# A token tower on eight cores: key bias rows, order of the stacked sums, mix activations in PSUM, and an earlier second transpose

**Profiler page.** One profiled execution on the slowest core, in us unless ns is written; L12 is line 12 of the kernel. 1 busy time (PEld: TensorE's weight loads), 2 busy tenths in 40 slices (PEclk: granted clock), 3 DMA queues, 4 the chain that ended last, 5 costly groups with the idle time before them and its releaser, 6 DMA issues.

```text
span 87.1 us, 1237 instructions; the slowest of 8 cores (83.2 to 87.1 us)
## 1 busy us (share of the span) xinstructions
PE 74.2 (85%) x425; PEld 63.2 (73%) x425; DVE 53.4 (61%) x130; ACT 41.9 (48%) x84; POOL 39.2 (45%) x46
## 2 busy tenths in 40 slices
PE   0499999999799758969978932999999999999980
PEld 0378748999273317739867921999997998999970
DVE  3725984599999999296997299423463954400120
ACT  5006305909999995375763890333021187173000
POOL 3678660299799999306073987222011030000000
PEclk9999995699999999999999999579999999999999
DMA  0485056188992000000000000000000000010111
GB/s 1 64 178 182 9 124 234 26 239 178 298 307 93 2 0 0 0 0 4 0 0 0 8 0 0 0 0 0 0 0 0 0 0 11 0 45 0 45 45 45
DMA packets 2646, 4.66 MB, mean 53 GB/s; under 512 B 618, under 2 KB 1992, under 8 KB 2640
## 3 DMA queue, kind: packets, MB, share of 16 engines
q1 hardware_dynamic: 2416, 4.47, 18.9%
q0 software_dynamic: 224, 0.12, 0.6%
HBM read 4.48 MB, written 0.39 MB: 56 GB/s over the span
## 4 chain that ended last, share of the span: by engine, by line
PE 62%; DVE 16%; POOL 10%; issue 4%; ACT 2%; DMA 2%; DVEq 0%; POOLq 0%
PE ps_o L1012 11%; PE ps_t L953 6%; PE ps_t L1012 4%; PE ps_c L884 4%; PE ps_c L885 4%; PE ps_c L880 3%; PE ps_c L879 3%; PE ps_c L882 3%; POOL resid L310 3%; PE ps_o L904 3%; POOL ev L288 3%; DVE act_a L622 3%; DVE act_b L625 2%; DMA ids<-in_ids 2%; DVE stats L549 2%
## 5 line engine op out<-in xcount | busy, mean ns | idle before, releaser
L269 POOL TENSOR_TENSOR rstd<-var_arg,minus_half 128x2 f32<-128x2 f32 x7 | 5.2, 743 | 19.3 <-DVE var_arg L566 14.0
L953 PE MATMUL ps_t<-still 128*128 128x512 f32 x15 | 5.7, 531 | 3.4 <-DVE still L773 3.4
L1012 PE MATMUL ps_o<-vf_w,work 128*128 128x192 f32 x48 | 8.3, 326 | 0.0
L468 ACT ACTIVATE work<-ps_c,vecs 128x256 f32<-128x256 f32 x12 | 5.7, 474 | 4.7 <-PE ps_c L885 3.5
L466 ACT ACTIVATE work<-ps_c 128x256 f32<-128x256 f32 x12 | 4.3, 386 | 7.6 <-PE ps_c L885 5.5
L1012 PEld LDWEIGHTS ps_o<-vf_w,work 128*128 128x128 f32 x48 | 7.7, 190 | 0.0
L953 PEld LDWEIGHTS ps_t<-still 128*128 128x128 f32 x15 | 3.7, 264 | 4.9 <-DVE still L773 3.4
L318 POOL TENSOR_TENSOR work<-work 128x256 f32<-128x256 f32 x6 | 3.6, 615 | 4.0 <-ACT work L466 4.0
L330 POOL DMA_INDIRECT h<-in_table,rows x4 | 4.3, 1084 | 1.5 <-issue 1.5
L310 POOL TENSOR_SCALAR resid<-h,rstd,shift 128x192 f32<-128x192 f32 x4 | 4.8, 1210 | 0.0
L734 DVE TENSOR_TENSOR work<-work 128x256 f32<-128x256 f32 x6 | 2.4, 423 | 3.6 <-ACT work L466 3.5
(11 more groups left out here) (228 smaller groups left out, 245.1 us busy)
## 6 DMA issues: line engine op xcount, KB each, us to landing
raw_kf<-in_w_kf SPq DMA_DIRECT2D x1, 768.0 KB, 5.5
raw_in<-in_w_in SPq DMA_DIRECT2D x1, 768.0 KB, 7.9
vf_w<-in_w_vf SPq DMA_DIRECT2D x1, 576.0 KB, 10.3
out_w<-in_w_out SPq DMA_DIRECT2D x1, 576.0 KB, 11.3
raw_qkv<-in_w_qkv SPq DMA_DIRECT2D x1, 384.0 KB
out<-resid SPq DMA_DIRECT2D x4, 96.0 KB, 1.6
raw_qkv<-in_w_qkv SPq DMA_DIRECT2D x1, 320.0 KB
wo_w<-in_w_wo SPq DMA_DIRECT2D x1, 288.0 KB, 3.6
```

Of the source, the lines that this page charges most:

```text
L269: g.tensor_tensor(rstd[:, e, k, :], var_arg[:, e, k, :], minus_half[:], ALU.pow)\
L468: a.activation(hid[:, m, half(h)], bank[:, 0:HT], ACT.Gelu, bias=vecs[:, B_IN + m:B_IN + m + 1])\
L953: mm(bank, still[:, 0:P], still[:], start=True, stop=True)
L1012: ins = mm(o, hid[:, m, j * P:(j + 1) * P], w[:, m, :], start=(m == 0), stop=(m == NH - 1))
```

**Timings so far.**

- time, median of 3 runs: 88.61 us (87.85 to 88.92)
- profiled execution: its own time: 88.89 us
- its span, slowest core (core 1): 87.1 us, mean clock 0.961
- spans of cores 0 to 7: 86.5, 87.1, 85.7, 83.5, 83.2, 83.4, 83.7, 86.2 us
- busy share on core 1: PE 85%, VectorE 61%, ScalarE 48%, GpSimd 45%

**Computes.**

```python
h = table[ids]                                  # gather of rows
x = layernorm(h)
# attention: bidirectional WKV
n = ln(x, ln1_w, ln1_b)
k, v, sr = n @ Wk.T, n @ Wv.T, sigmoid(n @ Wr.T)
y = (ef*af + eb*ab + ec*v) / (ef*bf + eb*bb + ec)   # forward scan, backward scan, own token,
                                                    # each relative to the common maximum M
x = x + (sr * y) @ Wo.T
# channel mix
n = ln(x, ln2_w, ln2_b)
x = x + sigmoid(n @ Wr_f.T) * (square(relu(n @ Wk_f.T)) @ Wv_f.T)
h = h + x
h = h + gelu(layernorm(h) @ W_in.T + b_in) @ W_out
```

**Modification.** Six things change. (1) The key bias is copied out of PSUM on all 128 partitions instead of one, and multiplied with a 128x512 tile `pick` that is one in its first row and zero elsewhere, instead of a one-row product with `ones`; its copy on ScalarE stands behind the rest of the weight rounding. (2) Nine `keep_warm` matmuls at the start become eight, and two groups of three around the key bias are taken out. (3) VectorE's and GpSimd's order around the first layer norm changes: inverse roots first, the bias copy and the low part of the weights later, the residuals earlier. (4) The stacked sums (B) are weighed and added ahead of the G scans, with their numerator in another bank. (5) The shifted mix activations `full_a` and `full_b` lie in PSUM instead of SBUF. (6) The second mix transposes stand ahead of the last two chunks of the first half, with ScalarE's rounding after four of its six reads, and GpSimd squares ahead of the second residual.

```diff
         out_w = sb("out_w", [P, NH, C])
         bias_qkv = sb("bias_qkv", [P, 3])
         bias_half = sb("bias_half", [P, 3])
-        key_row, ones = sb("key_row", [1, 2 * P]), sb("ones", [1, T])
+        key_rows, pick = sb("key_rows", [P, 2 * P]), sb("pick", [P, T])
         ln1b_rep = sb("ln1b_rep", [P, 2, P])
         eps = sb("eps", [P, 1])
-        full_a, full_b = sb("full_a", [P, HT]), sb("full_b", [P, HT])
         minus_half = sb("minus_half", [P, 2])
 
 
...
         swap_bank, f_arg_bank, g_weight_bank, s_weight_bank = ps_o[:, 1], ps_c[:, 3], ps_c[:, 2], ps_c[:, 1]
         den_bank = {"B": ps_o[:, 0, 0:HT], "A0": ps_t[:, 0, 0:HT], "A1": ps_t[:, 0, HT:T]}
         den_both = ps_t[:, 0, :]
-        num_bank = {"B": ps_o[:, 1, 0:HT], "A0": ps_c[:, 3, 0:HT], "A1": ps_t[:, 1, 0:HT]}
+        num_bank = {"B": ps_c[:, 1, 0:HT], "A0": ps_c[:, 3, 0:HT], "A1": ps_t[:, 1, 0:HT]}
+
+        def full_banks(event):
+
+            return ps_o[:, 0, 0:HT], ps_t[:, 1, 0:HT] if event == "mix0" else ps_o[:, 1, 0:HT]
 
         def ring_bank(event):
             return ps_c[:, (RING_ORDER.index(event) + 1) % 4]
...
                     in_offset=bass.IndirectOffsetOnAxis(ap=rows[:, j:j + 1], axis=0),
                     bounds_check=VOCAB - 1, oob_is_err=False).then_inc(gathered[j], 16)
             inv_sqrt("qkv0", 1)
+            inv_sqrt("qkv1", 1)
+            pool.wait_ge(normed_ready, 2)
             pool.wait_ge(rest_high, 2)
             g.tensor_tensor(qkv_w[:, 1, OTHERS], raw_qkv[:, 0, OTHERS], qkv_w[:, 0, OTHERS].bitcast(F32),
                             ALU.subtract).then_inc(rest_low, 1)
-            inv_sqrt("qkv1", 1)
             inv_sqrt("qkv0", 0)
             inv_sqrt("qkv1", 0)
             first_shift(0)
             first_shift(1)
+            first_residual(0)
             low_part(kf_w, raw_kf, kf_high, kf_low, 0)
             low_part(kf_w, raw_kf, kf_high, kf_low, 1)
             weigh_values(0)
-            first_residual(0)
+            first_residual(1)
             weigh_centre(centre_a, "A_centre", vA, slice(0, T))
             weigh_values(2)
             weigh_state(0, st_den, "F_den")
             weigh_values(1)
             weigh_state(0, st_num, "F_num")
             weigh_centre(centre_s, "S_centre", vS, half(0))
-            first_residual(1)
             low_part(rf_w, raw_rf, rf_high, rf_low, 0)
             low_part(rf_w, raw_rf, rf_high, rf_low, 1)
             inv_sqrt("mix1")
+            square(0)
             second_residual(0)
             second_residual(1)
-            square(0)
             low_part(in_w, raw_in, in_high, in_low, 0)
             low_part(in_w, raw_in, in_high, in_low, 1)
             square(1)
...
             act.wait_ge(key_in, 16)
             for part in range(2):
                 a.activation(qkv_w[:, 2 * part, KEYS], raw_qkv[:, part, KEYS], ACT.Identity).then_inc(qkv_high, 1)
-            act.wait_ge(key_row_filled, 1)
-            a.activation(key_row[:], key_row_bank[0:1, 0:2 * P], ACT.Identity).then_inc(key_row_ready, 1)
             act.wait_ge(qkv_in, 16)
             rest_part(1)
             rest_part(0)
+            act.wait_ge(key_row_filled, 1)
+            a.activation(key_rows[:], key_row_bank[:, 0:2 * P], ACT.Identity).then_inc(key_row_ready, 1)
             act.wait_ge(ident_in, 16)
             a.activation(minus_eye[:], ident[:, 0:P], ACT.Identity, scale=-1.0).then_inc(minus_eye_ready, 1)
             round_high("qkv0")
...
             take(vS[low, :], "vrB", low, bias_qkv)
             take(vS[up, :], "vrB", low, bias_qkv, slice(None, None, -1))
             weights("F")
+            weights("S")
             decay_factors(1)
-            weights("S")
             weights("G")
             weights("S_centre")
             take(rB[low, :], "vrB", up, bias_half, half(0), func=ACT.Tanh, scale=0.5)
...
             inv_sqrt("mix0")
             a.preload_act_table_set("gelu_and_others")
             round_high("mix0")
-            for m in range(NH):
+            for m in range(4):
                 take_ring(f"kf0.{m}")
             round_high("mix1")
+            for m in range(4, NH):
+                take_ring(f"kf0.{m}")
             take_ring("gate0")
             high_part(in_w, raw_in, in_high, 1)
             for m in range(NH):
...
             def split_shifted(event):
 
                 e, (bank_a, bank_b), c = LN.index(event), ln_banks(event), half(int(event[-1]))
-                up = slice(64, P)
+                (full_a, full_b), up = full_banks(event), slice(64, P)
                 dve.wait_ge(t_filled, e + 1)
                 v.tensor_scalar(full_b[up, :], bank_b[up, c], vecs[up, LN2_W + 1:LN2_W + 2],
                                 vecs[up, LN2_B + 1:LN2_B + 2], ALU.mult, ALU.add).then_inc(full_ready, 1)
                 dve.wait_ge(high_ready, 2 * e + 1)
-                after(v.tensor_scalar(full_a[:], bank_a[:, c], vecs[:, LN2_W:LN2_W + 1], vecs[:, LN2_B:LN2_B + 1],
+                after(v.tensor_scalar(full_a, bank_a[:, c], vecs[:, LN2_W:LN2_W + 1], vecs[:, LN2_B:LN2_B + 1],
                                       ALU.mult, ALU.add))
-                v.tensor_tensor(act_a[:, 1, c], full_a[:], act_a[:, 0, c].bitcast(F32), ALU.subtract)\
+                v.tensor_tensor(act_a[:, 1, c], full_a, act_a[:, 0, c].bitcast(F32), ALU.subtract)\
                     .then_inc(low_ready, 1)
                 dve.wait_ge(high_ready, 2 * e + 2)
                 v.tensor_tensor(act_b[0:64, c], full_b[up, :], act_b[up, c].bitcast(F32), ALU.subtract)\
...
                 step(v.memset(st_den[:, s, first:first + 1], 0.0))
                 step(v.memset(st_num[:, s, first:first + 1], 0.0))
             v.memset(eps[:], EPS).then_inc(eps_ready, 1)
-            v.memset(ones[:], 1.0).then_inc(ones_ready, 1)
+            after(v.memset(pick[:], 0.0))
+            v.memset(pick[0:1, :], 1.0).then_inc(pick_ready, 1)
             dve.wait_ge(vecs_in, 16)
             v.tensor_scalar(wu[:], vecs[:, DECAY:DECAY + 4], 1.0 / T, None, ALU.mult).then_inc(wu_ready, 1)
             dve.wait_ge(wu_ready, 1)
...
             v.tensor_tensor(qkv_w[:, 3, OTHERS], raw_qkv[:, 1, OTHERS], qkv_w[:, 2, OTHERS].bitcast(F32),
                             ALU.subtract).then_inc(rest_low, 1)
             tile_mean("qkv1", 0, row_statistics("qkv1", 0))
-            take_bias()
             variances("qkv1", tile_mean("qkv1", 1, row_statistics("qkv1", 1)))
             normalise("qkv0", h0)
+            take_bias()
             normalise("qkv1", h0)
+            row_variances("qkv0")
+            row_variances("qkv1")
             split_low("qkv0")
             split_low("qkv1")
-            row_variances("qkv0")
-            row_variances("qkv1")
             dve.wait_ge(wu_ready, 2)
             maxima(0)
             distance(0)
...
             scan_num(0)
             scan_den(2)
             scan_num(2)
+            weigh_state_s(st_den, "S_den")
+            weigh_state_s(st_num, "S_num")
             scan_den(1)
-            weigh_state_s(st_den, "S_den")
             scan_num(1)
-            weigh_state_s(st_num, "S_num")
             weigh_state_g(st_den, "G_den")
             weigh_state_g(st_num, "G_num")
             gate_values("B")
...
             def stacked(bank, state, name):
 
                 pe.wait_ge(dve_prod_ready, nth(DVE_PRODUCTS, name))
-                pe.wait_ge(st_ready, nth(STATES, "S_num" if name == "S_den" else "G_num"))
+                pe.wait_ge(st_ready, nth(STATES, "S_num"))
                 add(bank, eye, state[:, 2, half(0)], first=True)
                 add(bank, swap, state[:, 2, half_rev(0)])
 
...
                     ins.then_inc(last_filled, 1)
 
             pe.wait_ge(still_ready, 1)
-            keep_warm(ps_t[:, 1, :], 9)
+            keep_warm(ps_t[:, 1, :], 8)
             pe.wait_ge(vecs_in, 16)
             pe.wait_ge(key_in, 16)
 
...
                 mm(o, ln1b_rep[:, 0, :], cols[:, 0], start=True, stop=False)
                 ins = mm(o, ln1b_rep[:, 1, :], cols[:, 1], start=False, stop=True)
             ins.then_inc(key_row_filled, 1)
-            keep_warm(ps_t[:, 1, :], 3)
             pe.wait_ge(qkv_in, 16)
             for m, chunk in enumerate(BIAS_COLUMNS):
                 ins = bias_column(bias_bank, m, raw_qkv, QKV_COLS[chunk], ln1b_rep)
             ins.then_inc(bias_filled, 1)
             pe.wait_ge(key_row_ready, 1)
-            pe.wait_ge(ones_ready, 1)
-            mm(chunk_bank["kA"], key_row[:, 0:P], ones[:], start=True, stop=False)
-            mm(chunk_bank["kS"], key_row[:, P:2 * P], ones[:], start=True, stop=False)
-            keep_warm(ps_t[:, 1, :], 3)
+            pe.wait_ge(pick_ready, 1)
+            mm(chunk_bank["kA"], key_rows[:, 0:P], pick[:], start=True, stop=False)
+            mm(chunk_bank["kS"], key_rows[:, P:2 * P], pick[:], start=True, stop=False)
             pe.wait_ge(ident_in, 16)
             transposes("qkv0")
             keep_warm(ps_o[:, 0, :], 2)
...
```

(12 more changed lines are left out.)

**Forecast.** The wait that ends last at each place, and the slowest core, bound the time. Core 4 gains 4.7 us to span 78.5; plus 1.8 gives 80.3, or 82.0 with a slow stretch; predicted 81.7 us, range 79.6 to 84.2.

**After the run.** Change in run time: -8.2%.

The changed kernel took 81.29 us (median of 4 runs, 81.17 to 81.62) against 88.75 us for the kernel before on the same chip (median of 4, 87.85 to 88.92); the ratio is 0.918, with a 95% interval from 0.912 to 0.925. The profiled execution took 81.17 us with a span of 79.4 us on its slowest core.

The account below looks back on a forecast made before the run.

Parts of the forecast that it names:

- The front: Start of the kernel, core 4: without six fillers the transposes start near 11.9 us, not 13.11, and key scans follow; 1.1 us.
- The stacked sums: Middle of the kernel: sums formed ahead of the G scans remove VectorE's idle 1.72 us after the last weighed state; about 1.6 us.
- The mix activations: Mix stage: subtraction from PSUM takes about 0.5 us instead of 1.40; gains 0.4 us in the first half, 1.6 in the second.
- a misread stall: Second mix half: first three products of the chunk end near 50.4 us, the next runs at 51.98; a stall of 1.6 us.
- the faster split: Mix stage: VectorE's subtraction from PSUM, about 0.5 us instead of 1.40; with sooner transposes it removes the second half's 1.6 us stall.
- the earlier transposes: Second mix half: transposes 1.2 us sooner, which together with a faster subtraction remove the 1.6 us stall.
- The sum on core 4: Whole kernel on core 4: gains 1.1 + 1.6 + 0.4 + 1.6 = 4.7 us, span 78.5.
- The clock: TensorE's clock: core 1 comes near core 4; 80.3 us with no slow stretch, 82.0 if some core keeps one, as one usually will.
- both half-clock stretches of core 1: Core 1: its longer mix stall and 3.6 us at clock 0.53 behind it, costing 1.7, should go; gain over 7 us.
- this last term: End of the sum: some core usually keeps a slow stretch, so 82.0 us instead of 80.3.
- The way to no gain: Front and ahead of the mix stage: fewer fillers lose the clock, three stretches of 1.7 us eat the sum; about 87 us.

**Why the prediction was right, and where some of its steps missed.**

**The main cause.** The kernel gained 7.5 us (88.75 to 81.29) from two sources. On a core at full clock it gained 4.0 us (core 4, span 83.2 to 79.2): 1.0 us at the front, 1.6 ahead of the first gating in the attention part, 0.4 and 1.9 in the two halves of the mix stage, less 0.8 given back behind it. The rest is what the slowest cores had lost on top: core 1 ended 3.9 us behind core 4 before, and level with it now. Of these 3.9 us, 0.7 had arisen by the first key scan (17.50 against 16.81 us, behind a stretch at clock 0.53), 1.6 came from VectorE's second subtraction in the second mix half (2.04 us against 0.42), and the remaining 1.6 from the half clock behind it. So the largest part, about 5 of the 7.9 us that core 1 gained, came from one place, the second half of the mix stage. There VectorE's subtraction of two SBUF tiles waited for GpSimd, TensorE waited for VectorE, and behind the wait it ran at 1.2 GHz instead of 2.4. With the mix stage alone put back as before, the kernel took 82.69 us in the one execution in which all cores kept their clock and 85.6 to 87.1 in the three in which some did not.

**The front: right.** The forecast was that the first transposes start when the rows are normalised and not when the filler matmuls end, 1.1 us sooner. They start 1.04 us sooner, and the key scans 1.00. With the one-row key product and the fillers put back, the kernel took 83.05 us, and core 4's span was 1.1 us longer.

**The stacked sums: right.** The forecast was 1.6 us from VectorE's idle time ahead of the first gating, by forming the sums of the stacked channels sooner. It was 1.58 (2.58 gained there, 1.00 of it from the front). With these sums alone in their old place, the kernel took 82.72 us or more, a median of 84.10, and the idle 1.71 us was back.

**The mix activations: right in size, wrong in how the gain was made up.** The forecast was 0.4 us in the first half of the mix stage and 1.6 in the second; measured were 0.4 and 1.9. The 1.6 came from a misread stall: it took the first three products of the second half as done before the wait, but only two were. The third waited 1.32 us, to 51.53, and the fourth, which runs at 51.98, came after it; all in all the wait cost 1.9 us. And the prediction put the faster split down to the operand in PSUM and counted the earlier transposes as a second part of the same gain. The runs show two complete remedies for one ill: with SBUF operands and the new order the kernel took 81.36 us, with PSUM and the old order 81.37, with both 81.29, with neither 82.69 at best. VectorE's subtraction of two SBUF tiles takes 0.42 us alone; beside GpSimd it took 0.8 to 2.1, because it waits for the end of GpSimd's instruction (1.8 us long in the second half). The rule of the Trainium skill on the shared ports ("SBUF — State Buffer", section "SBUF: two separate sides") fits: it speaks of VectorE with two SBUF inputs, and with one input in PSUM the same subtraction took 0.42 us while GpSimd was at work.

**The sum on core 4: 0.7 us too good.** Forecast 4.7, measured 4.0. What failed is the assumption that the gain of the mix stage would pass on whole. At the end of the stage 4.89 us had been won, at the next layer norm's transposes only 4.06. VectorE's six squares read SBUF twice and now run beside GpSimd's residuals and low parts; they end 7.42 us after they begin, where before it was 4.88. The next layer norm comes late, and TensorE waits 0.97 us for it:

```profile
46.90 5.67 DVE work L740 x5
...
53.49 0.83 DVE work L740
```

These are the squares in the chain of waits that leads to those transposes in the changed kernel on core 4; TensorE's own products are not in it from 44 to 58 us. With the old order and the operand in PSUM the squares took 5.05 us, TensorE had no such wait, and of the 1.11 us by which its channel product started later, all but 0.29 was made good by the transposes. So what the new order wins in the mix stage is lost again at the squares. That GpSimd is what slows them is read from the trace; no run took it away from them.

**The clock: missed.** The forecast let both half-clock stretches of core 1 go, yet it held that one would usually stay on some core (82.0 us instead of 80.3). None did. All eight cores were at clock 1.0 in the profile, and the four times spread by only 0.45 us. What failed is this last term, 1.7 us for a stretch without a wait that would bring it. The runs show that losing the clock goes with what the kernel does: with the mix stage as before, seven of eight cores lost it in the profiled execution, with the front already changed. With eight filler matmuls in the same wait, every core kept 0.999 or more, and the time was 84.48 us instead of 86.19, though VectorE was just as late. The Trainium skill describes this too ("TensorE: Matmul & The Clock Gate", section "What's actually happening"): the clock depends on how busy the engine has been of late. The mix stage is not the only place, though. With the stacked sums alone put back, one to three cores ran at a mean clock of 0.979 in four of five executions, and with the one-row key product and its fillers put back, one or two did in two of four. No trace was taken of these, and where they lost the clock stays open.

**Luck in the number.** The two misses, a gain 0.7 us too good and most of a slow stretch of 1.7 us too many, pull in opposite directions and nearly cancelled, which is why the time fell so close to 81.7. That is luck: without the slow stretch the same sum would have said 80.3.

**The way to no gain: did not happen.** With fewer fillers, cores were to lose the clock at the front and again ahead of the mix stage. The first transposes now stand behind an idle 0.5 us, and no core lost it.

**What to carry to other kernels.**

Where a VectorE instruction with two SBUF inputs takes several times what the same shape takes elsewhere, look at what GpSimd did in that stretch before you count anything else, and either move one of the two or put one input in PSUM; doing both bought nothing more in time here. Then look at the next such pair down the line, since work moved forward may meet GpSimd again. Value a wait of TensorE by its length and by the half-clock stretch behind it, and on eight cores take the slowest core, not the average.

**What the runs showed of the hardware.**

VectorE and GpSimd started such a pair of instructions, each reading only SBUF, within 0.04 us of each other: VectorE's took 0.42 us on one core and 2.08 on another in one execution, and GpSimd's then took 2.11 or 1.81. In the three profiled executions with this pair, the engine whose row starts first went first on 21 of 24 cores; on two the rows start level, and on one it was the other way round by 0.01 us. So with all cores at full clock (the old mix stage with eight fillers), identical programs ended 1.3 to 2.0 us apart, at 80.7 us where VectorE went first and at 82.0 to 82.7 where GpSimd did.

An idle time as short as 1.3 us was followed by a half clock on some cores, here TensorE on core 7 of the kernel before (instructions, length, idle time ahead of them):

```profile
53.00 0.38 PE L882 MATMUL ps_c<-act_a,kf_w 128*128 128x256 f32 x1 [1.32 <-DVE act_a L622]
...
53.80 0.28 PE L879 MATMUL ps_c<-act_a,kf_w 128*128 128x256 f32 x1
...
54.23 0.41 PE L884 MATMUL ps_c<-act_b,kf_w 128*128 128x256 f32 x1
```

The matmuls turned slower (0.28 to 0.41 us) a microsecond after work had resumed, not at once. Core 4 of the same execution had a wait of the same 1.32 us, and its clock stayed at 1.00.

Not every loss of the clock followed a wait. On core 1 of the kernel before, TensorE was busy for all of the 3.3 us ahead of the half clock at the front (windows: us, TensorE's busy us first, then the clock after the five engines):

```profile
10.10:13.40 3.30, 3.30 (x13) 1.86 (x13) 2.54 (x11) 0.00 (x0) 2.13 (x3) 1.00 0.50 121
13.40:17.00 3.60, 3.60 (x18) 3.34 (x18) 2.19 (x6) 2.89 (x6) 0.20 (x1) 0.53 0.34 111
```

What it ran there were products of one row and matmuls on zeros. Whether these are the cause is not shown: core 4 ran them too and kept its clock.
